# Graph network, one core: normalized rows as GCN's gather table, last two groups outside the loop, GAT scores ahead of the other group's sums

### What is the reference?

```
x += GAT(GAT(h) -> relu)       # two softmax convolutions, 4 heads of 32
x += relu(n * segment_sum(n[src] * (h @ W)[src] * edge_weight, dst) + b)      # GCN
x += relu(graph_norm(GATv2(h, edge_attr)))                                   # 4 heads
x += attention_over_edges(h) @ Wo.T + bo                                     # 8 heads
```

### What was edited?

GCN's gather table holds the normalized rows themselves, scaled by `n`: `n` is multiplied into the scale of the normalization, ScalarE writes the rows straight to `node_rows`, and W is applied after the pass, where the sums were transposed with the identity. The table products of GCN with their transposes and copies are gone. In all passes the loop over groups ends two groups earlier, and these two follow it as code of their own. In GAT1 and GAT2 the sums of the group before take the order of GATV2 and ATTN, except in the very last group. On the way into GATV2 and ATTN the table products start one batch earlier.

```diff
--- before.py
+++ after.py
...
@@ -130,10 +131,13 @@
     zero, one = Group(0, 0, 0), Group(1, 1, 0)
     body(zero, None)
     body(one, zero)
-    with eng.Fori(1, GROUPS // 2) as it:
+    with eng.Fori(1, GROUPS // 2 - 1) as it:
         even, odd = Group(it * 2, 0, it), Group(it * 2 + 1, 1, it)
         body(even, Group(it * 2 - 1, 1, it - 1))
         body(odd, even)
+    n = GROUPS // 2 - 1
+    body(Group(2 * n, 0, n), Group(2 * n - 1, 1, n - 1))
+    body(Group(2 * n + 1, 1, n), Group(2 * n, 0, n))
     if tail is not None:
         tail(Group(GROUPS - 1, 1, GROUPS // 2 - 1))
 
...
@@ -407,6 +411,10 @@
         def batch(b):
             return range(TB * b, min(TB * b + TB, NI))
 
+        def finished_first(q, gr):
+
+            return q in (GAT1, GAT2) and isinstance(gr.g, int) and gr.g == GROUPS - 1
+
         def part(q, t):
             return range(TPART[q] * t, min(TPART[q] * (t + 1), NI))
 
@@ -468,7 +476,10 @@
                         return
                     for b in range(NB):
                         i0, i1 = batch(b)[0], batch(b)[-1] + 1
-                        sp.wait_ge(tab_made.sem, tab_made.at(q, parts_of(q, b)[-1] + 1))
+                        if q == GCN:
+                            sp.wait_ge(hn_made.sem, hn_made.at(q, b + 1))
+                        else:
+                            sp.wait_ge(tab_made.sem, tab_made.at(q, parts_of(q, b)[-1] + 1))
                         if q == ATTN:
                             store(rows_in_dram(gtab[q], i0, i1), kv_rows[:, i0:i1, :])
                             store(rows_in_dram(wtab[q], i0, i1), q_rows[:, i0:i1, :])
...
@@ -884,7 +895,11 @@
                         read = out_made if q in (GAT1, GATV2, ATTN) else res_added
                         pe.wait_ge(read.sem, read.at(q, b - 3))
                     for j, i in enumerate(batch(b)):
-                        last = tr(b_acc[b % 4][:, j * P:(j + 1) * P], node_columns(acc, i), ident)
+                        o = b_acc[b % 4][:, j * P:(j + 1) * P]
+                        if q == GCN:
+                            last = mm(o, node_columns(acc, i), wt(W_G), start=True, stop=True)
+                        else:
+                            last = tr(o, node_columns(acc, i), ident)
                     last.then_inc(acc_turned.sem, 1)
 
                 def turn_out(q, b):
@@ -931,13 +946,13 @@
                     pe.wait_ge(tab_made.sem, tab_made.at(q, PARTS[q]))
 
                 def to_next(q, nxt, residual):
-                    for b in range(NB + 6):
+                    for b in range(NB + 5):
                         if b < NB:
                             residual(q, b)
-                        if b >= 6:
-                            table(nxt, b - 6)
-                        if 5 <= b < NB + 5:
-                            turn_hidden(nxt, b - 5)
+                        if b >= 5:
+                            table(nxt, b - 5)
+                        if 4 <= b < NB + 4:
+                            turn_hidden(nxt, b - 4)
                     tables_done(nxt)
 
                 pe.wait_ge(prepared, 2)
@@ -956,7 +971,8 @@
                 tables_done(GAT2)
                 softmax_pass(GAT2)
                 turn_node_sums(GAT2)
-                to_next(GAT2, GCN, turn_sums)
+                for b in range(NB):
+                    turn_sums(GAT2, b)
                 gcn_pass(GCN)
                 to_next(GCN, GATV2, turn_sums)
                 loop_features(GATV2)
@@ -999,10 +1015,13 @@
             def normalize(q, b):
 
                 act.wait_ge(ln_made.sem, ln_made.at(q, b + 1))
-                if some(b + 1 - HN[q] // TB):
+                if q == GCN:
+                    act.wait_ge(loop_made.sem, loop_made.at(GAT2, b + 1))
+                elif some(b + 1 - HN[q] // TB):
                     act.wait_ge(hn_turned.sem, hn_turned.at(q, b + 1 - HN[q] // TB))
                 for i in batch(b):
-                    last = func(hn[:, i % HN[q], :], x[:, i, :], ACT.Relu, bias=lnv[:, 1, i:i + 1], scale=lnv[:, 0, i:i + 1])
+                    to = hrow[:, i, 0:D] if q == GCN else hn[:, i % HN[q], :]
+                    last = func(to, x[:, i, :], ACT.Relu, bias=lnv[:, 1, i:i + 1], scale=lnv[:, 0, i:i + 1])
                 last.then_inc(hn_made.sem, 1)
 
             def hidden(q, b):
@@ -1030,13 +1049,7 @@
                         act.wait_ge(tab_mm.sem, tab_mm.at(q, t + 1))
                         i0, n = part(q, t)[0], len(part(q, t))
                         bank = b_table[t % 2]
-                        if q == GCN:
-                            for j in range(n):
-                                last = func(hrow[:, i0 + j, 0:D], bank[:, j * D:(j + 1) * D], ACT.Copy,
-                                            scale=norm[:, 1, i0 + j:i0 + j + 1])
-                        else:
-                            last = func(hrow[:, i0:i0 + n, :], by_row(bank[:, 0:n * HW], HW), ACT.Copy)
-                        last.then_inc(tab_made.sem, 1)
+                        func(hrow[:, i0:i0 + n, :], by_row(bank[:, 0:n * HW], HW), ACT.Copy).then_inc(tab_made.sem, 1)
 
                 def softmax_pass(q):
                     H = HEADS[q]
@@ -1128,17 +1141,13 @@
                     if nxt == GCN:
                         func(norm[:, 1, :], norm[:, 0, :], ACT.Sqrt).then_inc(deg_root, 1)
                     deviation(nxt, 0)
-                    for b in range(NB + 4):
+                    for b in range(NB + 2):
                         if b + 1 < NB:
                             deviation(nxt, b + 1)
                         if b < NB:
                             normalize(nxt, b)
-                        if 3 <= b < NB + 3:
-                            hidden(nxt, b - 3)
-                        if b >= 4 and nxt == GCN:
-                            if b == 4:
-                                act.wait_ge(norm_made, 2)
-                            table(nxt, b - 4)
+                        if b >= 2 and nxt != GCN:
+                            hidden(nxt, b - 2)
 
                 for b in range(NB):
                     table(GAT1, b)
@@ -1203,7 +1212,12 @@
 
             def row_scale(q, b):
                 dve.wait_ge(ln_std.sem, ln_std.at(q, b + 1))
-                return step(v.reciprocal(lnv[:, 0, rows_of(b)], lnv[:, 2, rows_of(b)]))
+                scale = lnv[:, 0, rows_of(b)]
+                scaled_at = step(v.reciprocal(scale, lnv[:, 2, rows_of(b)]))
+                if q == GCN:
+                    dve.wait_ge(link_sem, scaled_at)
+                    scaled_at = step(v.tensor_tensor(scale, scale, norm[:, 1, rows_of(b)], ALU.mult))
+                return scaled_at
 
             def row_shift(b, scale_at):
                 dve.wait_ge(link_sem, scale_at)
...
@@ -1532,13 +1546,6 @@
                                                    in1=shift[0:TH, ::-1], op0=ALU.is_lt, op1=ALU.mult).then_inc(
                                 mend_made.sem, 1)
 
-                    def finish_before(before, starts):
-                        accumulate(before, 0, starts)
-                        for u in (2, 3):
-                            messages(before, u)
-                            accumulate(before, u - 1, starts)
-                        accumulate(before, 3, starts)
-
                     def body(gr, before):
                         for t in range(4):
                             one_hots(gr, t, oh[:, gr.par * GT + QT * t:gr.par * GT + QT * (t + 1), 0:W]).then_inc(
@@ -1548,9 +1555,13 @@
                             messages(before, 1)
                         row_pens(gr)
                         starts = windows(before) if before is not None else None
-                        early = q in (GAT1, GAT2)
-                        if before is not None and early:
-                            finish_before(before, starts)
+                        last = finished_first(q, gr)
+                        if last:
+                            accumulate(before, 0, starts)
+                            for u in (2, 3):
+                                messages(before, u)
+                                accumulate(before, u - 1, starts)
+                            accumulate(before, 3, starts)
                         if q in (GAT1, GAT2):
                             scores(gr)
                         elif q == GATV2:
@@ -1569,18 +1580,18 @@
                                     edge_scores(gr, t, "times")
                                 if t > 0:
                                     edge_scores(gr, t - 1, "sum")
-                        if before is not None and not early:
+                        if before is not None and not last:
                             accumulate(before, 0, starts)
                         carry(gr)
-                        if before is not None and not early:
+                        if before is not None and not last:
                             messages(before, 2)
                             accumulate(before, 1, starts)
```

(19 more changed lines are left out.)

### What did one profiled run look like?

One profiled execution on the slowest core, in us unless ns is written; L12 is line 12 of the kernel. 1 busy time (PEld: TensorE's weight loads), 2 busy tenths in 40 slices (PEclk: granted clock), 3 DMA queues, 4 the chain that ended last, 5 costly groups with the idle time before them and its releaser, 6 DMA issues.

```text
span 3429.8 us, 56744 instructions
## 1 busy us (share of the span) xinstructions
PE 2360.5 (69%) x16145; PEld 2030.4 (59%) x16145; DVE 1674.9 (49%) x5222; ACT 563.4 (16%) x1495; POOL 2079.0 (61%) x2136
## 2 busy tenths in 40 slices
PE   2776676647667666555555656776767488888888
PEld 2665565646556555555555545665655377777777
DVE  5344344433443444122222477778776556655654
ACT  3121121121111112100000111111211311111111
POOL 3766666367666664577777366666663465565561
PEclk7555555555555555555555667767776655555555
DMA  3222222122222220222222222222220232232231
GB/s 110 54 48 46 48 46 46 23 53 54 46 46 47 45 47 13 80 78 83 76 76 81 61 74 68 75 67 73 74 68 23 99 95 82 84 87 85 80 87 45
DMA packets 134119, 220.97 MB, mean 64 GB/s; under 512 B 54254, under 2 KB 80301, under 8 KB 133788
## 3 DMA queue, kind: packets, MB, share of 16 engines
q0 software_dynamic: 73216, 165.41, 18.9%
q1 hardware_dynamic: 60828, 54.72, 5.3%
HBM read 204.86 MB, written 15.10 MB: 64 GB/s over the span
## 4 chain that ended last, share of the span: by engine, by line
PE 47%; DVE 19%; issue 15%; POOL 10%; ACT 2%; DVEq 2%; DMA 2%; ACTq 0%; SPq 0%; POOLq 0%
PE bank L764 17%; POOL gathered_rows L585 10%; PE bank L768 7%; PE bank L714 5%; PE bank L751 4%; DVE scores L1437 3%; PE bank L746 3%; PE bank L742 2%; ACT one_hot_t L1060 2%; DVE edge_features L1425 2%; PE bank L697 2%; PE bank L857 2%; DMA gathered_rows<-gather_table,src_index 1%; DVE running_max L1464 1%; PE bank L778 1%
## 5 line engine op out<-in xcount | busy, mean ns | idle before, releaser
L585 POOL DMA_INDIRECT gathered_rows<-gather_table,src_index x2080 | 2003.1, 963 | 1077.0 <-issue 592.2
L764 PE MATMUL bank<-one_hot,messages 128*128 128x48 f32 x3328 | 760.0, 400 | 12.2 <-DVE acc L1400 4.7
L764 PEld LDWEIGHTS bank<-one_hot,messages 128*128 128x128 f32 x3328 | 700.8, 312 | 63.5 <-issue 28.4
L1400 DVE TENSOR_TENSOR acc<-acc,bank 128x48 f32 x416 | 84.2, 202 | 658.3 <-PE bank L768 647.8
L857 PE MATMUL bank<-one_hot,gathered_rows 128*128 128x48 f32 x832 | 201.4, 417 | 223.1 <-DMA gathered_rows<-gather_table,src_index 143.3
L857 PEld LDWEIGHTS bank<-one_hot,gathered_rows 128*128 128x128 f32 x832 | 185.2, 328 | 239.5 <-issue 194.9
L714 PE MATMUL bank<-identity,one_hot 128*48 128x128 bf16 x1664 | 238.8, 303 | 124.1 <-DVE one_hot L1351 61.6
L768 PE MATMUL bank<-one_hot,weights_and_max 128*9 128x48 f32 x3328 | 322.0, 268 | 0.0
L1380 DVE TENSOR_TENSOR messages<-gathered_rows,bank 128x512 f32<-128x512 f32 x416 | 271.9, 674 | 9.3 <-ACT weights_and_max L1074 3.8
L1060 ACT ACTIVATE one_hot_t<-bank 48x512 bf16<-48x512 bf16 (+1 forms) x364 | 213.9, 588 | 360.1 <-PE bank L714 357.9
L768 PEld LDWEIGHTS bank<-one_hot,weights_and_max 128*9 128x9 f32 x3328 | 232.5, 120 | 35.8
(11 more groups left out here) (196 smaller groups left out, 2839.4 us busy)
## 6 DMA issues: line engine op xcount, KB each, us to landing
gathered_rows<-gather_table,src_index POOLq DMA_INDIRECT x2080
edge_attr_ring<-in_edge_attr_dram SPq DMA_DIRECT2D x26, 512.0 KB
one_hot_t<-in_edge_attr_t_dram SPq DMA_DIRECT2D x52, 128.0 KB
edge_attr_ring<-in_edge_attr_t_dram SPq DMA_DIRECT2D x52, 128.0 KB, 2.7
window_rows<-window_table SPq DMA_DIRECT2D x208, 1.1 KB
window_rows<-window_table SPq DMA_DIRECT2D x104, 32.0 KB
gather_table<-node_rows SPq DMA_DIRECT2D x16, 198.0 KB, 3.1
gather_table<-node_rows SPq DMA_DIRECT2D x12, 256.0 KB, 2.3
```

What stands on the lines that cost most here:

```text
L585: g.indirect_dma_start(vring[:, par * GT + k, 0:ROWF[q]], None, gtab[q][:, :], bass.IndirectOffsetOnAxis(ap=idx_all[:, gr * GT + k:gr * GT ...
L764: mm(sums_of(path, u, j, ZR)[0], msg[:, u % 2, j, :], oh_wide[:, u % 2, j * P:j * P + W], start=j == 0 or path is WIDE, stop=j == QT - 1 o ...
```

### How long did it take before?

| | us |
|---|---|
| median of three runs (lowest to highest) | 3429.78 (3429.38 to 3433.24) |
| the profiled execution's own time | 3431.66 |
| its span | 3429.8 |
| TensorE matmul busy | 2360.5 (69%) |
| GpSimd busy | 2079.0 (61%) |
| VectorE busy | 1674.9 (49%) |
| ScalarE busy | 563.4 (16%) |

### What was expected?

The prediction took a 23.4 us a group loop through VectorE and TensorE, not GpSimd, to bound the two GAT passes; 3430 - 153 (GAT order) - 18 (GCN's table) - 4 (earlier tables) = 3255 us, range 3230 to 3310.

### What happened to the run time?

Run time went down by 4.8%.

The kernel after takes 3264.62 us (median, 3262.59 to 3268.06), the kernel before beside it 3430.07 us: a ratio of 0.9517, with an interval of 0.9500 to 0.9533, or 165.5 us less.

| stretch | before | after | difference |
|---|---|---|---|
| start to the transposes of GAT1's softmax sums | 676.1 | 602.6 | -73.5 |
| to GAT2's first gather | 43.3 | 43.3 | 0.0 |
| to the transposes of GAT2's softmax sums | 624.8 | 544.7 | -80.1 |
| to GCN's first gather | 53.0 | 36.2 | -16.8 |
| to GCN's first sums turned (with W after) | 528.4 | 528.7 | +0.3 |

The account below looks back on a forecast made before the run.

Parts of the forecast that it names:

- 23.4 us a group: GAT1 and GAT2: loop through VectorE and TensorE falls to the gathers' 20.0 us, 3.4 us less a group.
- 10 us given back: GAT1 and GAT2: taken off the 163 us gain for the last group's serial order and imperfect overlap.
- close a circle: GAT passes: scores waiting on gathers and late-freed slots loop through GpSimd, 24.6 us a group, about 3470 us; slower 0.03.
- The room under the gathers: GAT1 and GAT2: new loop laid out at about 19.5 us a group, under the gathers' 20.0 us.
- 163 us: GAT1 and GAT2: 3.4 us a group saved over some 24 groups in each of two passes.
- 18 us were forecast: Between GAT2 and GCN: normalizing back to back ends near 1376 us, store 2 to 3 us later, saving 18 us.
- 3.6 us a batch: Between GAT2 and GCN, kernel before: path left by products, transposes and copies, 3.6 us a batch.
- The earlier tables on two borders may give 2 us each: Ways into GATV2 and ATTN: table products starting earlier may save 2 us each, 4 us in the sum.
- W on the sums costs what the transposes did: GCN's sums: applying W takes as long as the identity transposes, so no term in the sum.
- its last term: Ways into GATV2 and ATTN: the 4 us subtracted for earlier tables on two borders.

Follow-up runs that it names:

- a half undo: Kernel after, with the old distances on the way into GATV2 and ATTN put back on TensorE and ScalarE but not VectorE: 3279.81 us, ratio 0.9577.

### Why was the prediction right, and where it was off?

**The main cause: GAT1 and GAT2 were bound by a serial loop through VectorE and TensorE, and the new order of the sums shortened it until the gathers bound them.** The forecast said that 23.4 us a group would fall to the 20.0 us that 16 gathers need, 153 us in two passes after 10 us given back. Measured: 73.5 and 80.1 us, 153.6 us in all. With the old order put back alone 153 of the 165 us were lost again (3412.3 us, before 3424.5 us), and with the order alone put into the kernel before 149.7 us were gained. In GAT2's loop GpSimd had waited 78.1 us for messages; after the change it waits there for nothing but its own issue, and in its place the scores wait for rows, 427.4 us in 49 waits over the two passes. That the gathers are now the limit shows where every fourth of them was left out in these passes: the kernel got some 64 us faster still.

**Slots freed later did not close a circle.** The forecast's strongest way to a slower kernel was that scores waiting for rows, and messages behind those scores, would hold up the next gathers. In both passes no gather but the first of each waited longer than 0.3 us, so the slots were always free in time.

**The room under the gathers was mis-sized.** I laid out the new loop at 19.5 us a group; with every fourth gather left out it ran at 18.7 us. It made no difference to the forecast, since the gathers bind at 20.0 us, but the next gain is larger than the forecast lets one think: that run was some 64 us faster than the kernel after.

**The 10 us given back were needed, but hardly for the last group; that the sum was met within 1 us is partly luck.** The forecast counted 3.4 us for 24 groups in each pass, 163 us, and gave back 10 us for the last group, which finishes the older sums first, and for imperfect overlap. The order of the last group costs nothing that can be seen: GAT1 and GAT2 took 557.1 and 544.7 us from the first gather on, and 556.2 and 546.2 us in the kernel before with the new order for the last group too. What is missing from 163 us lies elsewhere. From one group's scores to the next a pass has 25 steps; 22 of them got shorter by 3.2 us (GAT1) and 3.4 us (GAT2), the first two by 4.0 and 4.2 us together, and the last got longer by 1.1 and 0.7 us.

**GCN's table of normalized rows: right in its mechanism, its size not certain.** 18 us were forecast on the way from GAT2's sums to GCN's first gather, 16.8 us came between the two profiled executions. From the last full batch's vectors ScalarE now takes 1.0 us to normalizing them instead of 4.1, since no copies of transposes and products stand between, and the first gather follows the vectors after 5.4 us instead of 23.9 us. But the 3.6 us a batch that the forecast read from the kernel before are the price at the low level of TensorE's clock: there the granted clock was 0.50 over the whole way and a product took 2.08 us. With the same code on this way, in the kernel before with only the order of the sums changed, the granted clock rose to 1.00, a product took 1.16 us, a batch 2.3 us, and the way 47.7 us instead of 53.0. Against that the gain is 11.5 us. (The forecast took the vectors of the batch before for the last full one's, 1371.5 us for 1373.3 us; that moved nothing in its sum.)

**"The earlier tables on two borders may give 2 us each" failed on one border, and with it "W on the sums costs what the transposes did".** On the way into ATTN the gain was 0.6 us (78.8 to 78.2 us); over all runs this way took 78.8 to 79.8 us with the old distances and 76.8 to 78.2 us with the new, so 2 us are possible there. On the way into GATV2 the kernel lost 8.2 us (60.0 us after 51.7 us). The failed step is that I looked only at how much earlier the first table could start and put W at nothing. The loss has three parts.

- The first table started 1.7 us later, 22.5 us after GCN's first sums instead of 20.8. That is W: without it the same distances gave 19.5 us, and with W and the old distances it was 22.8 us. W in a product takes 50 instructions where the transposes took 25, and the first scaled sums on VectorE began 2.4 us after TensorE began on the sums, 1.2 us before the change. On the whole way W cost 2.3 us with the old distances (51.5 us, against 49.2 us in a run with an equal number of products at the low clock) and some 3.3 us with the new (57.4 and 57.5 us against 54.1).
- The second product came 9.6 us behind the first instead of 5.3 (5.1 with W and the old distances, 8.8 without W and with the new ones). That is the distances: the first product of a table now stood in TensorE's order in front of the sums of the last batch. Those came only after it, VectorE waited 7.3 us for them, ScalarE's normalization of batch 3 waited for VectorE, and the copy for the second product stood behind that normalization. The Trainium skill (TensorE: Matmul & The Clock Gate, Part 3, "The mechanism") says that matmuls start and end in program order; this trace agrees, the sums' product at 1782.47 us standing behind the table's at 1778.04 us.
- From the second product to the last it took 19.2 us instead of 17.0. That is the clock: between 1778 and 1797 us, with TensorE's products busy 13.8 of 19 us, the granted clock was 0.59 of full speed, for the most part the level of 1.2 GHz, and 0.99 after it, at 2.4 GHz. Three products took 3.78 us, where before two did, and where with the old distances put back only the first did. This part isn't fixed by the code: two other runs with the same code on this way had two such products and took 57.4 and 57.5 us, not 60.0.

**The sum.** 3430 - 153 - 18 - 4 gave 3255 us, and 3264.6 us came. With the 153.6, 16.8 and -7.6 us measured for those terms it is 162.8 us, so what the forecast missed is in the main its last term, by 11.6 us. The last 3 us of the span's 166.0 us lie in GATV2 (1.0 us), in ATTN's groups (1.0 us) and behind them (1.5 us, where no code changed). They were not taken apart: the same code differs by as much between runs.

### What carries over to other kernels?

Where a pass alternates between a chain of short steps on one engine and large products on another, put the products of the group before into the waits of the chain, and then ask what the next limit is: here it was the gathers at 20.0 us a group, read from the rows before, and that number made the forecast. When a software pipeline across in-order engines is shortened by a stage, follow the last batches and not the first: work moved forward can stand in front of what the last batch still needs, on each engine in turn, and the distances are best changed on all engines together (a half undo cost 10 us on one border). And a price read from one trace of a short stretch between two loops holds for the level of TensorE's clock in that trace: here the same code took 53.0 and 47.7 us on one such way, 51.7 and 49.2 us on another.

### What was not expected of the hardware?

- A 128x128 product of f32 by W shows as two instructions on TensorE, a transpose of the same size as one (50 against 25 for 25 blocks, at a median of 422 and 418 ns each). The first 20 blocks kept TensorE busy for 9.8 us, where 16 transposes took 3.4 us before.
- Short stretches between loops run at either level of TensorE's clock, and the level can differ between runs of one code: the product of the same eight instructions took 3.78 us at a granted clock of 0.50 and 1.99 us at 1.00, and on the way into GATV2 after the change three products were at the low level in one trace and two in two others. A hold-up there can so be paid a second time, some 2.2 us for each product that stays at the low level.
- GpSimd's row of a gather doesn't end with the data. The last gather of GCN after starts at 1748.56 us and its row lasts 0.94 us, but the rows land at 1752.0 us by the chain of waits. The Trainium skill (Perfetto Trace Analysis, "DMA Instruction — SWDGE (GPSIMD)") says the same, that the profile's end of such a DMA is the end of writing its descriptors; so 16 issues and, in this row, 2.5 us more are the price of a group's rows, and of the two only the issues repeat from group to group (20.0 us apart).
